# Cross attention, routing and shared expert as one program block, with other engines and buffers for parts of them

**Profiler page.** How to read it: one execution, slowest core, us unless ns; L and a number is a source line. 1 busy time by engine, 2 the same in 40 slices (tenths; PEclk the granted TensorE clock), 3 DMA queues, 4 the chain that set the end, 5 groups by cost and what they waited for, 6 DMA issues and landing times. The chain is left out here.

```text
span 946.4 us, 16076 instructions
## 1 busy us (share of the span) xinstructions
PE 888.6 (94%) x5722; PEld 796.7 (84%) x5722; DVE 648.9 (69%) x1345; ACT 520.6 (55%) x1237; POOL 371.3 (39%) x268
## 2 busy tenths in 40 slices
PE   6899999999999999899789888999999999999993
PEld 6799999999999998787678777888888888888883
DVE  5656564646465656536858875888888888878886
ACT  4555555556473746315434436665666565667654
POOL 1721212122121313035424414665757575756431
PEclk9999999999999999999999999999999999999997
DMA  6300000000000000300010021202021120200002
GB/s 226 103 10 23 1 22 0 22 0 22 0 22 0 11 11 2 126 12 1 1 65 7 6 75 45 90 31 87 24 87 47 63 86 29 90 22 23 24 1 89
DMA packets 16429, 37.99 MB, mean 40 GB/s; under 512 B 2048, under 2 KB 6912, under 8 KB 15232
## 3 DMA queue, kind: packets, MB, share of 16 engines
q1 hardware_dynamic: 15744, 35.29, 10.8%
q0 software_dynamic: 640, 2.10, 0.7%
HBM read 34.76 MB, written 2.62 MB: 40 GB/s over the span
## 5 line engine op out<-in xcount | busy, mean ns | idle before, releaser
L242 POOL TENSOR_TENSOR att_probs<-att_probs,att_share 128x512 f32<-128x512 f32 x64 | 66.3, 1039 | 193.9 <-DVE att_share L526 193.9
L1509 POOL TENSOR_TENSOR all_xT_lo<-moe_inner,all_xT_lo 128x512 fp32r<-128x512 f32 x64 | 82.6, 1291 | 83.2 <-ACT all_xT_lo L1695 80.6
L430 ACT ACTIVATE att_probs<-att_score,att_bias 128x128 f32<-128x128 f32 x256 | 90.5, 381 | 41.7 <-DVE att_bias L517 41.5
L1501 POOL TENSOR_TENSOR all_xT_hi<-moe_xe,all_xT_hi 128x1024 fp32r<-128x1024 f32 x31 | 74.5, 2402 | 63.4 <-ACT all_xT_hi L1649 62.5
L563 DVE SCALAR_TENSOR_TENSOR att_OT_lo<-att_mix,att_bv,att_OT_hi 128x512 fp32r<-128x512 f32 x64 | 45.8, 750 | 58.1 <-ACT att_OT_hi L468 58.1
L1695 ACT ACTIVATE all_xT_lo<-moe_inner 128x512 fp32r<-128x512 f32 x64 | 40.3, 629 | 76.1 <-DVE moe_inner L1766 76.1
L468 ACT ACTIVATE att_OT_hi<-att_mix,att_bv 128x512 fp32r<-128x512 f32 x64 | 43.5, 704 | 66.3 <-PE att_mix L50 66.2
L48 PE MATMUL att_proj<-att_xT_hi,att_Wq_hi 128*128 128x256 f32 x256 | 75.0, 293 | 0.5
L48 PE MATMUL att_acc<-att_Wo_hi,att_OT_hi 128*128 128x256 f32 x256 | 73.1, 285 | 1.6 <-DVE att_OT_lo L563 1.6
L303 PEld LDWEIGHTS att_score<-att_KT,att_QT 128*128 128x128 f32 x512 | 62.0, 195 | 12.2 <-issue 9.3
L49 PE MATMUL att_proj<-att_xT_lo,att_Wq_hi 128*128 128x256 f32 x256 | 72.3, 282 | 0.0
(11 more groups left out here) (306 smaller groups left out, 2900.6 us busy)
## 6 DMA issues: line engine op xcount, KB each, us to landing
all_stage<-in_expert_w SPq DMA_DIRECT2D x8, 1152.0 KB, 5.0
moe_spread<-soft_dram SPq DMA_DIRECT2D x64, 128.0 KB
all_scale<-in_expert_scale SPq DMA_DIRECT2D x8, 320.0 KB, 5.3
att_xT<-in_xT SPq DMA_DIRECT2D x8, 256.0 KB, 3.1
att_stage<-in_Wq SPq DMA_DIRECT2D x4, 512.0 KB, 5.6
att_stage<-in_Wo SPq DMA_DIRECT2D x4, 512.0 KB, 4.3
att_x_tok<-in_x_tok POOLq DMA_DIRECT2D x8, 256.0 KB, 3.1
out<-all_r SPq DMA_DIRECT2D x4, 512.0 KB, 3.0
```

The lines of the kernel that those rows point to most:

```text
L242: pool.tensor_tensor(p3, p3, each, ALU.mult).then_inc(prob_ready, 1)
L430: ins = act.activation(p_[:, c], score[b][:, c], ACT.Exp, bias=bias[b][:, h:h + 1], scale=SCALE, accum_out=m_[:, h:h + 1])
L1501: pool.tensor_tensor(xe[u % 2].lo[:, :], xe32[:, :], xe[u % 2].hi[:, :].bitcast(F32), ALU.subtract).then_inc(xe_lo, 1)
L1509: pool.tensor_tensor(innerT[u % 2].lo[at], inner[at], innerT[u % 2].hi[at].bitcast(F32), ALU.subtract).then_inc(inner_lo, 1)
```

**Starting point.**

| | us |
|---|---|
| median of 3 runs (950.09 to 954.1) | 953.04 |
| the profiled execution | 948.14 |
| its span, first to last instruction | 946.4 |
| from 387.2 to 390.7: end of self attention and the change to the next stage | 3.5 |
| from 390.7 to 485.4: `cross_attention` with its change to the next stage | 94.7 |
| from 485.4 to 567.0: `route_and_share` with its change to the next stage | 81.6 |
| from 567.0 to the end: `experts` | 379.4 |

**Computes.**

```python
# 1: self attention, 16 heads of 128, 4 key/value heads
x = layernorm(x + attention(x, Wq, Wk, Wv, Wo))
# 2: cross attention, 2 heads of 128; scores are summed over the batch
Q, K, V = (per head) x @ Wh, ctx @ Wh, ctx @ Wh
A = maximum(abs((Q @ K.T / sqrt(128) * decay).sum(over batches)), 1)
Y = normalise(A @ V over the 256 features) * gamma + beta
x = layernorm(x + (relu(x @ wg) * Y) @ wo)
# 3: mixture of 64 small experts in 8 groups of 8, six chosen per token, and a shared expert
scores = softmax(x @ gate_weight.T); flat = scores where in the top 6, else 0   # 64 per token
scalar = flat.reshape(8, 8).sum(-1)
soft = softmax(where(flat == 0, -1e9, flat) within each group of 8)
y = sum_f scalar_f * expert_f(x, soft_f)            # low-rank corrections weighted by soft_f
shared = (silu(x @ sh_gate.T) * (x @ sh_up.T)) @ sh_down.T
x = layernorm(x + y + shared)
```

**Modification.**

`cross_attention` and `route_and_share` become one function, `cross_and_route`, with one block and one set of eight PSUM banks: there is no barrier between them, and the queues of the shared expert follow those of the cross attention directly. To make room, the tensors that only the cross attention needs (`held`) lie where xT, softT, stage and W0 lie later. The parts:

1. In the first pair of self attention, `step_units(0)` (two projections, 24 matmuls) goes ahead of `scores(1)`.
2. gamma and beta are applied after the turn, on ScalarE, where the features are on the partitions (`affine`: four ACTIVATE of 128x256 a chunk, with scale and bias per partition). They take the place of ScalarE's two copies L876 and of GpSimd's L666 and L668; `gate_mix` then writes the turned product itself. The turn has Y as its input and no longer waits for the gates.
3. The first chunks of values are normalised in groups of 2, 2 and 4 tiles (`MIX`), three groups ahead of the loop. The eps of a square root is its bias, which takes out two small VectorE operations a chunk.
4. All `keep_busy` behind AT go but one of five matmuls.
5. The first `shared_in` and `logits` stand right behind the last output matmuls, and the turn of the last chunk's x stands behind the second `shared_in`.
6. The second softmax: exp straight from PSUM, the mask by one operation on VectorE, no maximum, the result written once. ScalarE writes the turned weights three times (`soft_high`: six copies of 32x512 a chunk) and the kept scores (`take_kept`).
7. GpSimd prepares the first expert's weights in eight pieces, one behind each remainder. The weights themselves are loaded as soon as the shared expert's are split.
8. In the last chunk the `shared_out` of halves stand between the logits and the shares, and the turned weights go to the gate and up banks, which are free then.

```diff
 # self_attention, TensorE
                 for j in range(KV):
 
+                    if j == 0 and weights:
+                        pe.wait_ge(w_lo, j + 5)
+                        for what in step_units(j, last):
+                            projects(what)
                     if not (last and j == KV - 1):
...
-                    if j == 0 and weights:
-                        pe.wait_ge(w_lo, j + 5)
...
-                    if j != 1:
+                    if j > 1 or j == 0 and not weights:
 # cross_and_route, GpSimd
+            for c in range(CHUNKS - 1):
+                whole_x2(c)
+            for u in range(CHUNKS * SI):
+                low_inner(u)
+                if u == 1:
+                    whole_x2(CHUNKS - 1)
+                if 2 <= u < 10:
+                    first_expert(u - 2)
 # TensorE, cross attention
-            gates(0, (0,))
-            pe.wait_ge(at_ready, 1)
-            mix_values(0)
-            gates(0, (1,))
-            mix_values(1)
-            keep_busy(pe, bank[4], ident, 8)
-            mix_values(2)
-            keep_busy(pe, bank[4], ident, 14)
...
+            pe.wait_ge(at_ready, 1)
+            mix_values(0)
+            mix_values(1)
+            gates(0)
+            keep_busy(pe, bank[4], ident, 5)
+            for c in range(CHUNKS):
+                turn_mix(c)
+                if c < CHUNKS - 2:
+                    mix_values(c + 2)
+                if c:
+                    turn_x2(c - 1)
+                outputs(c)
+                if c < CHUNKS - 1:
+                    gates(c + 1)
 # TensorE, routing and shared expert
+            def shared_out(c, halves=range(2)):
+                pe.wait_ge(inner_lo, SI * (c + 1))
+                for i in halves:
...
+                    if c < CHUNKS - 2 and i:
+                        logits(c + 1)
...
+            shared_in(0, 0)
+            logits(0)
+            shared_in(0, 1)
             for i in range(2):
                 pe.wait_ge(turned2_lo, 2 * (CHUNKS - 2) + i + 1)
-            keep_busy(pe, bank[0], ident, 14)
             turn_x2(CHUNKS - 1)
-            keep_busy(pe, bank[0], ident, 10)
+            shared_in(0, 2)
+            for c in range(CHUNKS - 1):
+                shared_in(c + 1, 0)
+                turn_kept(c)
+                shared_in(c + 1, 1)
+                flat(c)
+                if c < CHUNKS - 2:
+                    shared_out(c)
+                    shared_in(c + 1, 2)
+                    soft_out(c)
+            shared_in(CHUNKS - 1, 2)
+            logits(CHUNKS - 1)
+            shared_out(CHUNKS - 2)
+            soft_out(CHUNKS - 2)
+            shared_out(CHUNKS - 1, (0,))
+            turn_kept(CHUNKS - 1)
+            flat(CHUNKS - 1)
+            shared_out(CHUNKS - 1, (1,))
+            soft_out(CHUNKS - 1)
 # ScalarE
+            def affine(c):
...
+                for i in range(2):
+                    act.wait_ge(y_turned, 2 * c + i + 1)
+                    if c:
+                        act.wait_ge(wyt_out, 2 * (c - 1) + i + 1)
+                    for k in range(DK):
+                        at = slice(k * 2 * P, (k + 1) * 2 * P)
+                        ins = act.activation(YT[i][:, at], bank[4 + i][:, at], ACT.Identity, bias=beta[:, k:k + 1],
+                                             scale=gamma[:, k:k + 1])
+                    ins.then_inc(yt_out, 1)
...
                 if c:
                     deviation(c - 1)
+                affine(c)
+                if c:
                     normalise_x2(c - 1)
+                    for i in range(2):
+                        high_x2(2 * (c - 1) + i)
                 if c < CHUNKS - 2:
-                    normalise_mix(c + 2)
+                    normalise_mix(c + 3)
...
+            def soft_high(c):
+                for n in range(GROUPS):
+                    act.wait_ge(soft_turned, GROUPS * c + n + 1)
+                    for at in (0, 2 * GR):
+                        ins = act.activation(softT[n][at:at + GR, c * CT:(c + 1) * CT], soft_bank(c, n)[0:GR, :], ACT.Copy)
+                    if c:
+                        act.wait_ge(soft_stored, 16 * GROUPS * c)
+                    act.activation(softT32[:, n * CT:(n + 1) * CT], soft_bank(c, n)[0:GR, :], ACT.Copy
+                                   ).then_inc(softT32_ready, 1)
```

More of the change, by code:

```diff
@@ new lines, in cross_and_route @@
+        inv_raw = m.sb("inv_raw", FK, mybir.dt.int32, E)
+        inv = m.sb("inv", FK, F32, E)
+        rows = m.sb("rows", 1, F32, E)
+        onehot = m.sb("onehot", FK, F32, E)
+        EX = E + 8 - TOPK
+        top1, mass, part = m.sb("top1", TT), m.sb("mass", TT), m.sb("part", TT)
+        e1, soft1 = m.sb("e1", TT * E), m.sb("soft1", TT * EX)
+        top8, rest = m.sb("top8", TT * 8), m.sb("rest", TT * EX)
+        kept = m.sb("kept", TT * E)
+        keptT = m.sb("keptT", CT, F32, E)
@@ new lines, in shared_in @@
+            def shared_in(c, k):
+                u = c * SI + k
+                if u >= 2:
+                    pe.wait_ge(inner_ready, u - 1)
+                elif u == 0:
+                    pe.wait_ge(route_lo, 1)
+                    pe.wait_ge(y_ready, 2 * CHUNKS)
+                    pe.wait_ge(turned2_lo, 2)
+                else:
+                    pe.wait_ge(wyt_out, 2 * CHUNKS)
+                for W_, bank_ in ((Wg, gate_bank), (Wu, up_bank)):
+                    for d in range(DK):
+                        mm = product(pe, bank_[u % 2][:, :], W_[:, (d * SI + k) * P:(d * SI + k + 1) * P],
+                                     xT[:, d * B * S + c * CT:d * B * S + (c + 1) * CT], first=d == 0, last=d == DK - 1)
+                mm.then_inc(up_ready, 1)
@@ L1381, in experts @@
+            soften(c)
+            shared_out(c, (1,))
+            split_soft(c)
+def experts(nc, a, r, stats, ident, xT, xT32, softT, share_of, soft_dram, stage, scale, W0, dq0, soft_stored, expert_in):
     m = Memory(nc, "moe")
@@ L1474, in scale_next @@
             def scale_next(e, first=False):
-                if not first:
+                if first:
+                    pool.wait_ge(expert_in, 64)
+                else:
                     pool.wait_ge(w_in, e * 32 - 32)
```

922 lines of the change are left out of this document (459 added, 463 removed).

**After the run.** New time over old: 0.990, so faster.

The changed kernel takes 941.94 us (median of 4 runs, 938.77 to 946.97) against 952.73 for the kernel before (4 runs, 950.09 to 954.10): ratio 0.990, 95% interval [0.9866, 0.9934], some 10.8 us faster. The profiled execution of after took 940.39 with a span of 938.7; that of before 948.14 with 946.4. So the two profiles differ by 7.7 us, and the traces can explain that much.

A forecast was written before the change was run, and what follows sets the result against it. TensorE was taken as the longest engine in both joined stages, its idle time and filler winnable. Terms -2.0 - 7.5 - 8.1 + 2.3 + 1.0 + 1.7 = -12.6 gave 935.5 profiled, 940 as median; range 935 to 945.

The forecast's parts named there:

- the slower rival: Shared expert: ScalarE bounds each chunk, 25.2 us a chunk, giving 959 us; chance 0.08.
- Self attention: First pair: projections fill the gap before the second scores; -2.0 us, between 0 and -4.2.
- Between the stages: Last cross-attention outputs to first shared-expert matmul: the 8.1 us of filler, turn and stage change go; -8.1.
- Cross attention: From AT to the last outputs: 41.6 us of work plus 6.4 of waits, outputs ending 7.5 us earlier.
- Routing: Routing and shared expert: 69.7 us of work plus waits and drain make 83.9 against 81.6; +2.3.
- one sign that was named for a wrong forecast: Routing chunks of over 20 us; other signs were silu waiting for the six copies, or cross chunks as long as before.
- The half clock: TensorE at 1.2 GHz behind waits: new waits shorter but more, two falls as before; net 0.
- Table loads: ScalarE in the joined stage: each load costs 1.28 us, without the skill page's further 1.38 of drain.
- The contention term: VectorE operations of SBUF standing until a GpSimd operation ends: +1.0 us, between -2.3 and +4.
- The cold start of the experts: TensorE stands some 4.4 us before the experts, one more clock fall: +1.7, or 0 if it stays up.
- The step from the profile to the median: Whole kernel: before's median lies 4.9 us above its profile; the same step takes 935.5 to 940.
- chunk 3: 1.0: Routing: TensorE's waits in the last chunk of the shared expert, entered as 1.0 us.

The follow-up runs named there:

- The filler experiments: Changed kernel plus filler matmuls ahead of the turns of x, ahead of the reordering and behind the last turned weights: 936.67 us; with only the last of these, 941.36.
- no affine alone: Kernel before, with gamma and beta of the cross attention left out altogether: 944.01 us, ratio 0.9910 to the kernel before.
- tail: Changed kernel, but the first shared-expert matmuls stand behind the turn and split of the last chunk's x again, without filler: 949.29 us, ratio 0.9966 to before.
- last chunk 10.0: Changed kernel, but in the last chunk TensorE goes from logits straight to kept-score turn and reordering, shared outputs behind: 951.98 us, ratio 0.9999 to before.
- the filler that was left out: Changed kernel plus filler ahead of the turns of x, ahead of the reordering and behind the last turned weights: 936.67 us, 5.3 less than the changed kernel.
- taking two waits of the routing away: Changed kernel, some filler, kept scores of chunks 1 and 2 copied on VectorE, their logits behind both halves of shared outputs: 936.33 us, ratio 0.9828 to before.
- one kernel: Changed kernel with only the 36 filler matmuls behind the last turned weights: 941.36 us, ratio 0.9888 to the kernel before.
- another: Changed kernel with the last chunk in plain order, shared outputs behind the kept-score turn and reordering: 951.98 us, ratio 0.9999 to the kernel before.
- the kernel with its waits filled: Changed kernel plus filler ahead of the turns of x, last logits and experts, with routing copies and logits moved: 931.04 us, ratio 0.9786 to before.

**Why the prediction was right, and where it was not.**

The direction, the time (940 for 941.94) and the mechanism were right: TensorE's idle time and filler between AT and the experts were there to be won, ScalarE did not set the pace of the shared expert (from logits to logits 19.55 and 21.0 us, where the slower rival had 25), though it releases the waits of 1.4 before the reorderings, and nothing kept the stages apart. That the time came within 2 us is in part luck: two errors in the steps cancel, as the last item shows. No run undoes the lighter softmax or the pieces of the first expert's weights (parts 6 and 7) by themselves, so what they gave isn't shown. By its steps:

- **Self attention**, -2.0: measured -1.5 to -1.7 alone (interval 0.1 to 3.3), and 1.7 by the start of the next stage in after's trace. Right, as far as that can be told.
- **Between the stages**, -8.1: right to the tenth in the trace; the experiment that undoes the overlap loses 7.4.
- **Cross attention.** Its waits were forecast as 6.4 (1.8, 0.3, 2.15, 2.15), and measured as 6.7 (1.80, 0.39, 2.39, 2.12), with the releaser named. But the outputs end at 472.09, where 469.9 less 2.0 was forecast, 4.2 late. Of that 1.1 are AT, ready at 420.96 and not 419.85 (0.3 of it self attention, 0.5 a wait for x ahead of it); 1.7 is the half clock; 0.3 the waits; the other 1.1 are small times at starts and the filler. The prediction has 0.6 "for five fillers", but `keep_busy` with 5 shows as ten matmuls in the trace (L57, x10), 1.1 us from start to start.
- **Routing.** The sum of its waits, 14.2 (4.0 + 2.7 + 2.1 + 1.0 + 4.4), is what was measured, 14.2, but by chance, since the places differ: 2.9 up to the logits of chunk 1 for 4.0, and 5.4 in the drain for 4.4. The 1.3 before the reordering is luck too: its own terms (5.5 to 6.1, and 0.6) less TensorE's 6 give 0.1 to 0.7. Measured are 1.43 and 1.39, since the copies begin 1.3 late, behind a rounded product (505.37, with the weights turned at 504.07). TensorE's work came out at 71.8 instead of 69.7, and 1.7 of these 2.1 are again half clock. +4.3 instead of +2.3. From logits to logits a chunk takes 19.55 (496.30 to 515.85) and then 21.0, so one sign that was named for a wrong forecast, over 20, did show; 1.7 of the 21.0 is the fall. A second one showed as well, silu waiting for the six copies:

```profile
508.23 0.59 ACT L1191 ACTIVATE all_softT<-cross_bank 32x512 f32<-32x512 f32 x1
508.73 0.57 ACT L1164 ACTIVATE all_ctxT<-cross_bank 128x512 f32<-128x512 f32 x1
```

  The matmuls for this silu had ended by 506.7, and it starts with the end of the copies. Its price lies in the wait of 1.43 before the reordering, which the forecast held.
- **The half clock**, "two falls as before, net 0": this is the step that was wrong. The work in both stages had been counted at full clock, so the falls of before were already gone from the sum; two falls in after then had to be entered at 1.7 each, 3.4, and not at 0. It also missed a third fall of before, 1.7 us at 457 behind the wait of 2.92, where the gates take 4.26 instead of 3.62:

```profile
459.52 4.26 PE L775 MATMUL cross_bank<-all_cross_w,all_xT 128*128 128x256 f32 x16
```

  The filler experiments show that the falls hang on the small waits: with these filled, the falls there go, and 5.3 us by the medians with them.
- **Table loads.** ScalarE of the kernel after, in order of time:

```profile
476.08 1.28 ACT L1164 ACT_TABLE_LOAD   x1
477.38 0.60 ACT L1164 ACTIVATE all_ctxT<-cross_bank 128x512 f32<-128x512 f32 x1
```

  The load takes 1.28 and the silu follows 0.02 behind it, as in the earlier trace rows. Of the ten table loads from the last outputs on eight have the next ACTIVATE 0.01 to 0.02 behind them, and behind the other two (500.64, 519.21) ScalarE waits for matmuls. So the row decided rightly against the drain of 1.38 us that the Trainium skill (ScalarE: Activation LUTs, What ACT_TABLE_LOAD costs) adds.
- **The contention term**, +1.0: VectorE did stand beside GpSimd (at 496.69 an operation takes 0.75 instead of 0.18, at 497.87 one 0.91 instead of 0.42), but TensorE turns the weights that come from these without a wait, at 503.04. 1.0 too much. The cold start of the experts, +1.7, was measured as 1.4.
- **The step from the profile to the median.** The sum gave 935.5 for the profiled execution, which took 940.39: 4.9 too little. The forecast then added 4.9, since the profile of before lay that much under its median; after's lay only 1.6 under. This hid 3.3 us of the error. The profile of before was a lucky execution, under every other run of that kernel here (949.40 at the least): the same kernel with self attention reordered was profiled at 953.83, later than before, though its median is earlier, with falls of the clock at 34, 474 and 532 that the profile of before doesn't have.

What the prediction did not price at all is the order of the last chunk. It entered as "chunk 3: 1.0" among the waits; 1.6 were measured (0.78 and 0.86), and it was so little only because of that order: without it 10 us are lost, the whole of the gain. The parts aren't additive (no affine alone -8.4, tail 7.4, last chunk 10.0, the filler that was left out 5.3 the other way), and a long stand also brings a fall.

**What to carry to other kernels.**

Count TensorE's work at the clock it will have: a wait that replaces filler often brings a fall behind it. Here falls began behind waits of 1.1 us and longer, though not behind each (none behind the 2.12 in after, none behind the 3.35 in before), and cost 1.7 us and up to 5; filler of the wait's length gave that back. When a wait is covered, look for what the next link does at the same moment on the shared resource, as VectorE's 0.16 beside GpSimd's sum; taking two waits of the routing away gave nothing, because the next link was as late; 5 us more came only where that link was shortened too and the small waits were filled. And before adding an offset from a profile to a median, compare where the clock falls in it with a second profile.

**What the runs showed that was not expected.**

- A fall may last long after the wait ahead of it: TensorE was busy for 2.00 of 2.00 us at a granted clock of 0.50 until 524 in one kernel, where the last wait of over 1 us ended at 511.8, and until 556 in another, eight us behind its stand.
- With the same queue a fall comes or stays away from run to run: the four runs of after had a mean granted clock of 0.991, 0.987, 0.981 and 0.980, and took 938.77, 940.39, 943.50 and 946.97 us. They spread over 8.2 us, the five of the kernel with its waits filled over 2.3.
- Leaving gamma and beta out of the kernel before gave by the medians 8.4 us, nearly as much as the whole change with its eight parts (10.8); in the profiles it was 4.5 and 7.7.
